# Three buffer slots instead of two for the expert groups, with another order of groups, routing and splits

**Profile.** The page is one execution under the profiler, slowest core; times in us unless marked ns, Lnnn a source line. Parts: engine busy times, 40 slices in busy tenths (PEclk is TensorE's granted clock), DMA queues, the critical chain, the costliest instruction groups (busy, mean ns, idle before and its releaser), DMA issues. The chain is left out here.

```text
span 99.9 us, 2135 instructions
## 1 busy us (share of the span) xinstructions
PE 89.7 (90%) x666; PEld 83.0 (83%) x666; DVE 67.1 (67%) x227; ACT 54.3 (54%) x134; POOL 47.5 (48%) x85
## 2 busy tenths in 40 slices
PE   5979998998997689956899999999999999999770
PEld 5746987885986669946799999999999999999750
DVE  1275699889798986951194557657552649999881
ACT  0606399976997754230879556676665742243200
POOL 6335250899999677798992200000000006777300
DMA  1879999991000033335940002353398310258414
GB/s 35 249 228 364 348 348 354 385 368 57 10 0 0 0 108 105 112 105 166 298 165 7 0 0 88 122 167 105 108 338 292 105 59 23 82 166 241 125 59 151
DMA packets 14298, 15.09 MB, mean 151 GB/s; under 512 B 1480, under 2 KB 13648, under 8 KB 14160
## 3 DMA queue, kind: packets, MB, share of 16 engines
q1 hardware_dynamic: 12928, 12.72, 39.0%
q0 software_dynamic: 768, 2.10, 6.5%
q10 hardware_dynamic: 592, 0.14, 0.6%
HBM read 8.92 MB, written 6.04 MB: 150 GB/s over the span
## 5 line engine op out<-in xcount | busy, mean ns | idle before, releaser
L469 POOL DMA_INDIRECT xin<-ys_rows,slot x8 | 8.4, 1047 | 28.2 <-DMA ys_rows<-ys 26.0
L776 PE MATMUL bank<-W,hT_hi 128*128 128x256 f32 (+1 forms) x90 | 17.1, 282 | 0.0
L1387 DVE TENSOR_TENSOR hT_lo<-bank,hT_hi 128x256 fp32r<-128x256 f32 (+1 forms) x16 | 6.6, 415 | 12.0 <-ACT hT_hi L1004 12.0
L776 PE MATMUL bank<-W,hT_lo 128*128 128x256 f32 (+1 forms) x45 | 13.5, 299 | 1.0 <-DVE hT_lo L1412 1.0
L776 PEld LDWEIGHTS bank<-W,hT_hi 128*128 128x128 f32 x90 | 13.9, 189 | 0.0
L736 PE MATMUL bank<-W,hsT_hi 128*128 128x256 f32 x64 | 10.6, 287 | 1.9 <-POOL W L444 1.9
L444 POOL TENSOR_TENSOR W<-gu_raw,W 128x256 fp32r<-128x256 f32 x16 | 11.5, 744 | 0.0
L736 PEld LDWEIGHTS bank<-W,hsT_hi 128*128 128x128 f32 x64 | 8.6, 189 | 2.1 <-DVE h L1376 2.1
L710 PE MATMUL bank<-hsT_hi,W 128*128 128x256 f32 x64 | 10.3, 282 | 0.0
L736 PE MATMUL bank<-W,xsT_hi 128*128 x60 | 10.2, 291 | 0.0
L776 PEld LDWEIGHTS bank<-W,hT_lo 128*128 128x128 f32 x45 | 8.5, 190 | 1.2 <-DVE hT_lo L1412 1.2
(11 more groups left out here) (136 smaller groups left out, 224.3 us busy)
## 6 DMA issues: line engine op xcount, KB each, us to landing
gu_raw<-_ffn_expert_gate_up_dram SPq DMA_DIRECT2D x4, 512.0 KB, 8.1
xs_rows<-zeros SPq DMA_DIRECT2D x1, 1920.0 KB, 12.1
xin<-xs_rows SPq DMA_DIRECT2D x7, 256.0 KB, 3.9
ys_rows<-ys SPq DMA_DIRECT2D x7, 256.0 KB, 2.2
x_sb<-in_x_dram SPq DMA_DIRECT2D x4, 256.0 KB, 5.8
down_raw<-n_L_ffn_expert_down_dram SPq DMA_DIRECT2D x2, 512.0 KB, 8.4
gu_raw<-score_rows SPq DMA_DIRECT2D x1, 1024.0 KB, 4.8
out_dram<-x_sb SPq DMA_DIRECT2D x6, 128.0 KB, 1.8
```

Of the source, the lines that this page charges most:

```text
L469: nc.gpsimd.indirect_dma_start(out=yg[:, r, j], out_offset=None, in_=ys_rows, in_offset=bass.IndirectOffsetOnAxis(ap=slot[:, r, j:j + 1], ...
L776: last = nc.tensor.matmul(dsts[t][:, t * N:(t + 1) * N], a[:, k % 2, t], W[:, e, w], start=first, stop=end, skip_group_check=True)
L1387: nc.vector.tensor_tensor(hT_lo[:, k % 2, part_of(k, t)], BANKS[HT][:, 0:2 * P].rearrange("q (t r) -> q t r", t=2)[:, part_of(k, t)], hT_h ...
```

**Timings so far.**

- three runs: 101.16, 101.23, 99.94 us; median 101.16
- profiled execution: 101.65 us, span of its instructions 99.9 us
- busy: TensorE (PE) 89.7 us, its weight loads (PEld) 83.0, VectorE (DVE) 67.1, ScalarE (ACT) 54.3, GpSimd (POOL) 47.5
- PE busy from 52 to 90 us: 100% in every stretch of 4 or 5 us
- PE busy from 44 to 48 us: 2.20 of 4.00 us; POOL 3.72
- DVE busy from 75 to 80 and from 85 to 90 us: 2.25 and 4.67 of 5.00 us
- granted clock: 1.00 throughout

**Task.**

```python
x = x + xattn(layernorm(x), ctx, Wq, bq, Wk, bk)      # softmax(q k^T) applied over the features
hs = layernorm(x)
probs = softmax(hs @ router_gate.T)                   # 8 experts
scores, ids = top_k(probs, 2); scores /= scores.sum(-1)
for each row and each of its 2 experts e:
    gate, up = split(hs @ gate_up[e])                 # 256 -> 2 x 128, interleaved
    out += score * ((up * silu(gate)) @ down[e])      # 128 -> 256
x = x + out
```

**Patch.** Group buffers go from two slots to three (`DEPTH = 3`), and gate_up has bank 1 as a third; the wide halves rotate over three banks each. The first scatter waits for its own batch alone. The four engine lists are reordered: groups 0 to 2 start before the attention of batch 3, its transposes and routing move behind groups 6 to 9, GpSimd makes `gu_lo(4)` ahead of the scatters and `down_lo(1)` behind them, and the wide groups are interleaved anew.

```diff
+        DEPTH = 3
-        h = sb("h", [P, 2, 2, I])
+        h = sb("h", [P, DEPTH, 2, I])
...
-        GU, UP, HT, YS, XT = (2, 3), (5, 7), 4, 6, 7
+        HT, YS, XT = 4, 6, 7
+        GU, WIDE_GATE, WIDE_UP = (2, 3, 1), (3, 2, YS), (5, XT, 0)
...
                 if i == 0:
-                    for b in SORTED:
-                        pool.wait_ge(hs_ready[b], LT)
+                    pool.wait_ge(rows_zeroed, 16)
+                if j % LT == 0 and r == 0:
+                    pool.wait_ge(hs_ready[SORTED[j // LT]], LT)
+                if i == 0:
                     pool.wait_ge(slot_ready, 1)
-                    pool.wait_ge(rows_zeroed, 16)
...  GpSimd
             gu_lo(2)
-            down_lo(1)
             gu_lo(3)
+            gu_lo(4)
             inv_sqrt2(2)
             neg_mean_rstd2(2)
-            gu_lo(4)
             scatter(0)
...
             scatter(7)
+            down_lo(1)
+            gu_lo(5)
             down_lo(2)
-            gu_lo(5)
+            down_lo(3)
+            gu_lo(6)
+            down_lo(4)
+            gu_lo(7)
             inv_sqrt2(3)
             neg_mean_rstd2(3)
-            gu_lo(6)
-            down_lo(3)
-            down_lo(4)
-            gu_lo(7)
             down_lo(5)
...  TensorE
             gate_up_group(0)
+            gate_up_group(1)
             probs_transposes(3)
-            gate_up_group(1)
+            gate_up_group(2)
             attend(3)
+            transpose_h(0)
+            gate_up_group(3)
+            transpose_h(1)
+            gate_up_group(4)
+            down_group(0)
+            transpose_h(2)
             load_experts()
-            transpose_h(0)
-            gate_up_group(2)
-            transpose_h(1)
-            gate_up_group(3)
-            down_group(0)
-            gate_up_group(4)
-            transpose_h(2)
             down_group(1)
             gate_up_group(5)
             transpose_h(3)
             down_group(2)
-            hs_transposes(3)
             transpose_h(4)
+            down_group(3)
             transpose_rows(0)
-            down_group(3)
-            route_logits(3)
+            transpose_h(5)
+            down_group(4)
             transpose_rows(1)
             gate_up_group(6)
-            down_group(4)
-            transpose_h(5)
+            down_group(5)
             transpose_rows(2)
             gate_up_group(7)
-            down_group(5)
             transpose_h(6)
+            hs_transposes(3)
...
             gate_up_group(9)
+            route_logits(3)
...
             wide_half(22, 0)
+            wide_half(21, 1)
             down_group(19)
+            wide_half(23, 0)
             wide_half(22, 1)
-            wide_half(23, 0)
             down_group(20)
             wide_half(23, 1)
...  VectorE, end
             wide_h_lo(20)
             wide_up(22)
+            wide_h(22)
             wide_h_lo(21)
-            wide_h(22)
             combine_first(2)
             combine(2)
             wide_up(23, 0)
             wide_up(23, 1)
             wide_h(23, 0)
+            wide_h(23, 1)
             wide_h_lo(22)
-            wide_h(23, 1)
```

More of the change, by code:

```diff
@@ L153, in cross_attention_moe_kernel @@
         xsT_lo = sb("xsT_lo", [P, 2, NT, 2, P], f32r)
-        tanh_g = sb("tanh_g", [P, 2, 2, I])
-        gated = sb("gated", [P, 2, 2, I])
-        h = sb("h", [P, 2, 2, I])
-        up_s = sb("up_s", [P, 2, L])
-        hT_hi = sb("hT_hi", [P, 2, 2, P], f32r)
-        hT_lo = sb("hT_lo", [P, 2, 2, P], f32r)
+        tanh_g = sb("tanh_g", [P, DEPTH, 2, I])
+        gated = sb("gated", [P, DEPTH, 2, I])
+        h = sb("h", [P, DEPTH, 2, I])
+        up_s = sb("up_s", [P, DEPTH, L])
+        hT_hi = sb("hT_hi", [P, DEPTH, 2, P], f32r)
+        hT_lo = sb("hT_lo", [P, DEPTH, 2, P], f32r)
         ys = sb("ys", [P, 2, 2, N])
         BANKS = [ctx.enter_context(nc.psum_tensor(f"bank{i}", [P, 512], f32)) for i in range(8)]
-        GU, UP, HT, YS, XT = (2, 3), (5, 7), 4, 6, 7
+        HT, YS, XT = 4, 6, 7
+        GU, WIDE_GATE, WIDE_UP = (2, 3, 1), (3, 2, YS), (5, XT, 0)
         ACC = {0: (0, 0), 3: (1, HT)}
@@ L238, in cross_attention_moe_kernel @@
                         [0, 1, 2, 0, 1, 2, 1, 0, 2, 3, 2, 1, 0, 1, 2, 4, 5, 6, 3, 7, 6, 0, 6, 3, 6, 1, 5, 3, 1, 6, 7, 5, 6,
-                 7, 3, 1, 5, 5, 5, 5, 1]))
+                 7, 3, 1, 5, 5, 5, 5, 5]))
         ACT_READS = ["C0", "C1", "K0", "Q0", "Q1", "C2", "K2", "Q2", "X0", "A0", "A1", "X1", "X2", "A2", "C3", "H1",
@@ L262, in wide_no, with gu_bank, wide_bank @@
             return sum(is_wide(i) for i in range(k))
+        def gu_bank(k):
+            return BANKS[GU[k % DEPTH]]
+        def wide_bank(k, half):
+            return BANKS[(WIDE_GATE, WIDE_UP)[half][wide_no(k) % DEPTH]]
         def part_of(k, t):
@@ L684, in transpose_rows @@
                 last.then_inc(xt_filled, 1)
[L686 to L693, removed]
             def wide_half(k, half):
                 kind, e, b = GROUPS[k]
+                w = wide_no(k)
+                dst = wide_bank(k, half)
                 if half == 0:
-                    wait_gate_up_read(k)
+                    if w >= DEPTH:
+                        pe.wait_ge(silu_ready, k - DEPTH + 1 - TANH_GROUPS)
+                    elif WIDE_GATE[w] == YS:
+                        pe.wait_ge(ys_ready, SG)
+                    else:
+                        last_user = max(i for i in range(k) if not is_wide(i) and gu_bank(i) == dst)
+                        pe.wait_ge(h_ready, last_user + 1)
                     if e == 0:
                         wait_drained(pe, f"H{b}")
-                elif wide_no(k) >= 2:
-                    pe.wait_ge(up_s_ready, wide_no(k) - 1)
-                elif UP[k % 2] == XT:
+                elif w >= DEPTH:
+                    pe.wait_ge(up_s_ready, w - DEPTH + 1)
+                elif WIDE_UP[w] == XT:
                     pe.wait_ge(xt_lo_ready, SG)
+                elif WIDE_UP[w] == ACC[DENSE[0]][0]:
+                    pe.wait_ge(done[DENSE[0]], LT)
                 else:
-                    wait_bank_free(UP[k % 2], None)
+                    wait_bank_free(WIDE_UP[w], None)
                 terms = [(lo, w, c) for lo, w in ((0, 1), (0, 0), (1, 0)) for c in range(NT)]
                 for i, (lo, w, c) in enumerate(terms):
-                    last = nc.tensor.matmul(BANKS[(GU, UP)[half][k % 2]][:, 0:L],
+                    last = nc.tensor.matmul(dst[:, 0:L],
                                             W[:, e, 2 * w + c, half * I:(half + 1) * I],
@@ L717, in gate_up_group @@
                 kind, n, b = GROUPS[k]
-                wait_gate_up_read(k)
+                if k < DEPTH:
+                    wait_bank_free(GU[k], None)
+                else:
+                    pe.wait_ge(h_ready, k - DEPTH + 1)
                 if kind == "dense":
@@ L726, in gate_up_group @@
                     pe.wait_ge(xt_lo_ready, n + 1)
-                dst = BANKS[GU[k % 2]]
+                dst = gu_bank(k)
                 terms = [(lo, half, c) for lo, half in ((0, 1), (0, 0), (1, 0)) for c in range(NT)]
@@ L747, in transpose_h @@
                 for t in range(group_tiles(k))[part_of(k, t)]:
-                    last = nc.tensor.transpose(BANKS[HT][:, t * P:(t + 1) * P], h[:, k % 2, t], ident[:])
+                    last = nc.tensor.transpose(BANKS[HT][:, t * P:(t + 1) * P], h[:, k % DEPTH, t], ident[:])
                 last.then_inc(ht_filled, 1)
@@ L775, in down_group @@
                             first, end = i == 0, i == 2
-                        last = nc.tensor.matmul(dsts[t][:, t * N:(t + 1) * N], a[:, k % 2, t], W[:, e, w],
+                        last = nc.tensor.matmul(dsts[t][:, t * N:(t + 1) * N], a[:, k % DEPTH, t], W[:, e, w],
                                                 start=first, stop=end, skip_group_check=True)
@@ L783, in last_down @@
                 pe.wait_ge(h_ready, so_far(k, t))
-                nc.tensor.matmul(BANKS[ACC[b][t]][:, t * N:(t + 1) * N], h[:, k % 2, t], down_raw[:, e], start=False,
+                nc.tensor.matmul(BANKS[ACC[b][t]][:, t * N:(t + 1) * N], h[:, k % DEPTH, t], down_raw[:, e], start=False,
                                  stop=True, skip_group_check=True).then_inc(down_filled, 1)
@@ L888, in _ @@
             down_group(13)
-            wide_half(18, 0)
             transpose_h(15)
@@ L892, in _ @@
             down_group(14)
+            wide_half(18, 0)
+            down_group(15)
+            wide_half(19, 0)
+            down_group(16)
             wide_half(18, 1)
-            wide_half(19, 0)
-            down_group(15)
+            wide_half(20, 0)
             wide_half(19, 1)
-            wide_half(20, 0)
-            down_group(16)
+            down_group(17)
+            wide_half(21, 0)
             wide_half(20, 1)
-            wide_half(21, 0)
-            down_group(17)
-            wide_half(21, 1)
             down_group(18)
             wide_half(22, 0)
+            wide_half(21, 1)
```

(123 more changed lines are left out.)

**Estimate beforehand.** TensorE was taken to bound the kernel, with VectorE the limit at the end. 101.16 - 0.8 (front) + 0.9 (end) = 101.3 us; with part of the tail loss perhaps absorbed by finish(0), 101.0 us was likeliest, range 99.2 to 102.2.

**Outcome.** Change in run time: +4.2%.

The kernel after takes 104.93 us, the median of 10 runs (104.32 to 106.1), against 101.11 us before; the ratio is 1.0425, with a 95% interval from 1.0371 to 1.0478. It is slower by 3.8 us, outside the predicted range.

A forecast was written before the change was run, and what follows sets the result against it.

The forecast's parts named there:

- TensorE is busy without a gap from 52 to 90 us: TensorE's stretch from 52 to 90 us: it bounds the kernel there, so an extra slot buys nothing.
- The filled gap: TensorE's 1.43 us idle for batch 0's logits: group 1 fills it, but it returns as a longer wait at down_group(1).
- the gate of group 5: GpSimd's gu_lo(5), made after eight scatters: opens about 0.74 us earlier because down_lo(1) left the queue ahead of them.
- The gain at the front: TensorE's idle time before 52 us: the new order gains about 0.8 us there.
- Work moved into the later stretch: Batch 3's transposes and routing, 1.3 us of TensorE work, move later for 0.9 us of group work; 0.1 us more counted.
- The end loses about 0.9 us: Kernel's end, limited by VectorE: low part of h(22) ready about 2.6 us after the last half instead of 1.7.
- The strongest way to the other side: VectorE ahead of TensorE by the end, the tail loses nothing and both idle gaps close: 98.5 us; faster by over 2%, 0.2.

**Why the prediction was wrong.**

The forecast was 101.0 us, no change; measured were 104.93 us against 101.11, slower by 3.8 us. Two causes make it, and both were shown by taking them away. The larger is TensorE's new order of the batch 3 halves together with their third banks: with batch 3's stretch put back on all engines the kernel took 102.43 us, with TensorE's order and banks alone put back 103.2 us. The second is a wait of 2.46 us on TensorE behind which the clock fell to half: with 18 matmuls that only fill that wait it took 103.24 us. With batch 3's stretch put back and the wait filled it took 100.38 us, the time of the kernel before within the uncertainty (ratio 0.993 to 1.0049). The forecast had no term for either.

- **TensorE is busy without a gap from 52 to 90 us, so an extra slot cannot buy anything there.** This is where the forecast failed most: it took from this that the stretch could not change, and priced only the last microseconds of the new order in it. A stretch without gaps can still lose. The third bank for the up halves is the one in which batch 0 accumulates, so the up half of group 18 stands behind batch 0's last down: it begins 8.73 us after the first wide half instead of 5.83. VectorE, which needs it, was busy 5.55 of the 8 us from 86.1 to 94.1 us, where it had been busy 7.46 of the 8 us at the same place of the kernel before (84 to 92), and TensorE came to wait for the low parts of h that VectorE makes. From the first wide half to down of group 22 the kernel took 22.37 us instead of 19.82. Of these 2.55 us, 2.04 lie between the first and the last half, which the forecast put at nothing. With TensorE's order and banks put back the stretch took 20.56 us, which shows that they are the cause; the way from there over VectorE is read from the traces.
- **The filled gap returns as a longer wait, first at down of group 1; the gate of group 5 opens about 0.74 us earlier.** Both right. The 1.43 us wait went, one of 2.46 us came, and group 5 started 14.57 us after group 0 instead of 15.51, 0.94 us earlier. The missing term is the clock. In the profiled execution before, the two waits of 1.43 and 1.95 us left the granted clock at 1.00; behind the wait of 2.46 us it was 0.72 from 44 to 48 us and 0.85 from 48 to 52, in part at the lower of its two levels, 1.2 GHz, and group 5 took 2.25 us instead of 1.47 for group 4 ahead of the wait. The Trainium skill says in "TensorE: Matmul & The Clock Gate", section "HAM oscillation — how this bites in real kernels", that a wait between bursts of matmuls can throttle the clock so that the next burst starts slow; the trace agrees, with 0.72, though the waits of the example there are 3 to 5 us and 2.46 us was enough here. What is not known is what a fall costs the kernel before: 6 of 24 runs of it had a mean clock of 0.983, no trace shows where it fell in them, and they were not slower than the rest (100.86 to 101.18 us; the others 99.62 to 101.82).
- **The gain at the front is about 0.8 us.** Group 0 to group 6 took 21.89 us against 21.74, and 20.98 with the wait filled, 0.76 us less than before. But about 0.4 us of that is work that only moved behind group 6, and up to the first wide half the kernel with the wait filled took 45.61 us from group 0 where the kernel before took 45.26. So the gate opened earlier as forecast, and the gain was gone by the first wide half even at the full clock.
- **Work moved into the later stretch, priced with its better order at a gain of 0.1 us.** From group 6 to the first wide half the kernel lost 1.57 us. About 0.4 us is the net work moved in, batch 3's transposes and routing (1.3 us) against a down and a transpose (0.9 us). TensorE's two timelines, laid beside each other, place most of the rest: about 0.2 us ahead of batch 3's transposes at their new place, 0.36 us ahead of the transpose of group 7's h (59.78 us, 0.20 us of it a named wait for a low part of h), and 0.46 us around the last tiles of sorted rows (70.36 us). There the profile after names no wait; the profiles of five of the six other variants of the kernel after name one of 0.2 to 0.6 us for the rows read back. No run isolated this stretch. With both causes put right it still took 25.22 us against 23.52, and from group 0 to down of group 22 that profile is 0.88 us longer than the one before. Its group 0 began 1.35 us earlier; whether this is the change's doing or chance stays open, and so it may be in part luck that the two times agree.
- **The end loses about 0.9 us by the new last order of VectorE.** The direction was right, the size too large. The low part of h(22) was ready 3.03 us after the start of the last wide half instead of 2.51, a loss of 0.5 us. With that order alone put back it was 2.64 us and the kernel took 104.51 us, 0.4 us less, which the scatter of the runs does not set apart from no change.

The strongest way to the other side, as the forecast had it, was a faster kernel; that both the front and the wide stretch could lose more than they gained was given a chance of 0.15 and no mechanism.

**What to carry to other kernels.**

A wait that grows by merging two shorter ones can cost more than its length: look at the granted clock of the stretch behind it, and if it fell, fill the wait with harmless matmuls to see what the clock is worth (here 1.7 us). Then check a stretch together with the next one: work that moved from one into the other looks like a gain in the first. When a buffer gets another slot, ask whose bank it takes and when that is free; the order that this forces on the producer may starve the next engine for microseconds (here 2.9 us later), even where the producer itself never idles. An engine that idles more in the middle of a stretch and is full at its end was the sign of it here.

**What the hardware showed that was not expected.**

- The clock did not fall during the 2.46 us wait but behind it: the first matmuls after it, down of group 1, still ran at 0.28 and 0.40 us, the full-speed times, and the slow ones came 1.9 us after the wait's end, within group 5. In the kernel with the wide stretch put back, after a wait of 2.45 us, it was slow from the second row on:

```profile
41.59 0.36 PE L791 MATMUL bank<-W,hT_lo 128*128 128x256 f32 x1 [2.45 <-POOL W L459]
41.79 0.52 PE L791 MATMUL bank<-W,hT_hi 128*128 128x256 f32 x2
42.10 0.42 PE L791 MATMUL bank<-W,hT_lo 128*128 128x256 f32 x1
42.32 0.63 PE L791 MATMUL bank<-W,hT_hi 128*128 128x256 f32 x2
```

- TensorE's long wait hid another cost: with the wait filled, 1.21 us of idle time remained ahead of the added matmuls, where TensorE's list holds only the reading of the experts' numbers and a wait for a bank. The trace has that reading, 2.09 us from 38.1 us, up to the first added matmul (40.25). In the kernel after it took 2.08 us from 40.5 us, inside the wait of 2.46 us.
- Group 0 began between 28.3 and 30.7 us in the eight profiles, though next to nothing ahead of it differs. Single profiles are compared from there, and a cause of half a microsecond is settled neither by one profile nor by the few timed runs here.
